# Selective scan: the opening of the first group of 512 positions, with four banks, one convolution on TensorE, and step sizes per block

## The edit

It concerns the first group only; elsewhere only semaphore counts are renumbered. The four projections go to four banks of their own (those of the drives and the weights, which are unused until then) in place of the two rotating ones. The convolution of block 2 is done by TensorE with four diagonal matrices (as in all later groups), the other three by VectorE as before. The 48 rows begin when the first half of u is there. The step sizes are computed per block of 512 columns, in place of both blocks at once, in another order of the functions; VectorE does the subtraction of one and the correction of the logarithm in combined instructions, and it writes the weight dt*u straight into PSUM in place of ScalarE's two copies. The first decay waits for block 0 alone.

```diff
+ON_PE, ON_DVE = 2, (0, 1, 3)
...
+        opening = lambda m: (drive + weight)[m]
...
             def dt_rest(i, h):
 
-                pool.wait_ge(S["one_off"], 2 * i + h + 1)
+                pool.wait_ge(S["one_off"], 2 * i + h)
                 g.tensor_tensor(out=flat(ex[:, :, :]), in0=half(dt, h), in1=flat(ex[:, :, :]), op=ALU.subtract).then_inc(S["rest_done"], 1)
 
...
+            def first_project(m):
+                pe.wait_ge(S["xT1_full"], DH)
+                for hh in range(DH):
+                    ins = t.matmul(opening(m)[:, :], w_in[:, hh, m * P:(m + 1) * P], xT1[:, hh, :], start=(hh == 0), stop=(hh == DH - 1))
+                ins.then_inc(S["opened"], 1)
...
                 pe.wait_ge(S["u_out"], MB * f + m + 1)
-                pe.wait_ge(taps_in[m], 16 * f)
+                if f == 0:
+                    pe.wait_ge(S["taps_made"], CONV * (m + 1))
+                else:
+                    pe.wait_ge(taps_in[m], 16 * f)
                 out = take("conv", f, m)
                 for k in range(CONV):
                     ins = t.matmul(out[:, :], tap_of(m, k), ubuf[:, m, k:k + GN], start=(k == 0), stop=(k == CONV - 1))
                 fill(ins, "conv", f, m)
 
             def rows(f):
-                pe.wait_ge(S["u_full"], 2 * (f + 1))
                 out = take("rows", f, 0)
                 for m in range(MB):
+                    if m % 2 == 0:
+                        pe.wait_ge(S["u_full"], 2 * f + m // 2 + 1)
                     ins = t.matmul(out[0:48, :], w_x[:, m, :], u_of(f, m), start=(m == 0), stop=(m == MB - 1))
                 fill(ins, "rows", f, 0)
...
             turn1(0, 0)
             turn1(0, 1)
             for m in range(MB):
-                project(0, m)
+                first_project(m)
+            conv(0, ON_PE)
             pe.wait_ge(S["diags"], MB)
             rows(0)
             steps(0, 0)
...
+            def first_projected(m):
+                act.wait_ge(S["opened"], m + 1)
+                out = opening(m)
+                a.activation(ubuf[:, m, CONV - 1:], out[:, :], ACT.Copy).then_inc(S["u_out"], 1)
+                if m != ON_PE:
                     a.activation(out[:, :], out[:, :], ACT.Identity, scale=conv_w[:, m, CONV - 1:CONV], bias=conv_b[:, m:m + 1])\
                      .then_inc(S["conv_in"], 1)
+
+            def first_convolved():
+                out = filled("conv", 0, ON_PE)
+                a.preload_act_table_set("silu_and_others")
+                act.wait_ge(S["first_taps"], 2)
+                a.activation(u_half(0, 0), flat(pre(0)[:, :, :]), ACT.Silu).then_inc(S["u_full"], 1)
+                a.activation(pre(1)[:, ON_PE - 2, :], out[:, :], ACT.Identity, bias=conv_b[:, ON_PE:ON_PE + 1]).then_inc(S["first_conv"], 1)
+                act.wait_ge(S["first_taps"], len(ON_DVE))
+                act.wait_ge(S["first_conv"], 1)
+                a.activation(u_half(0, 1), flat(pre(1)[:, :, :]), ACT.Silu).then_inc(S["u_full"], 1)
+                a.preload_act_table_set(LN_SET)
+
+            def first_steps(m):
+                out = filled("steps", 0, m)
+                act.wait_ge(S["u_full"], 2)
+                a.activation(ex[:, m, :], out[:, :], ACT.Abs, bias=dt_b[:, m:m + 1]).then_inc(S["first_abs"], 1)
+                act.wait_ge(S["first_abs"], m + 1)
+                a.activation(ex[:, m, :], ex[:, m, :], ACT.Exp, scale=-1.0).then_inc(S["first_ex"], 1)
+                act.wait_ge(S["first_ex"], m + 1)
+                a.activation(ln[:, m, :], ex[:, m, :], ACT.Identity, bias=1.0).then_inc(S["first_w"], 1)
+                act.wait_ge(S["first_w"], m + 1)
+                a.activation(dt[:, m, :], ln[:, m, :], ACT.Ln).then_inc(S["first_log"], 1)
+                a.activation(ramp[:, m, :], out[:, :], ACT.Relu, bias=dt_b[:, m:m + 1]).then_inc(S["dt_abs"], 1)
...
                 i, q = divmod(n, Q)
                 h, k = divmod(q, NS)
-                act.wait_ge(S["dt_done"], 2 * i + h + 1)
+                if n:
+                    act.wait_ge(S["dt_done"], 2 * i + h + 1)
                 since(act, "scan_done", 2 * n + 2 - DR)
                 for s in (2 * n, 2 * n + 1):
                     m = 2 * h + s % 2
+                    if n == 0:
+                        act.wait_ge(S["first_dt"] if s == 0 else S["dt_done"], 1)
                     a.activation(decay[s % DR][:, :], dt[:, m, :], ACT.Exp, scale=a_neg[:, m, k:k + 1]).then_inc(S["decay_done"], 1)
...
             turned1(0, 1)
             halos(0)
             for m in range(MB):
-                projected(0, m)
-            convolved(0)
+                first_projected(m)
+            first_convolved()
             rows_out(0)
-            steps_raw(0, 0)
-            steps_raw(0, 1)
-            steps_exp(0, 0)
+            first_steps(0)
+            first_steps(1)
             act.wait_ge(S["ln_one"], 1)
-            steps_log(0, 0)
             act.wait_ge(S["a_neg"], 1)
-            moves(0, 0)
             decays(0)
             decays(1)
             act.wait_ge(S["w_in"], LOADED)
...
             def first_tap(m, k):
 
-                b = TURN["project", 0, m][0]
+                at, sums_ = ON_DVE.index(m), opening(m)[:, :]
                 if k == 0:
-                    dve.wait_ge(S["conv_in"], m + 1)
+                    dve.wait_ge(S["conv_in"], at + 1)
                 else:
-                    dve.wait_ge(S["conv_step"], (CONV - 2) * m + k)
+                    dve.wait_ge(S["conv_step"], (CONV - 2) * at + k)
                 taps = lambda out: v.scalar_tensor_tensor(out=out, in0=ubuf[:, m, k:k + GN], scalar=conv_w[:, m, k:k + 1],
-                                                          in1=bank[b][:, :], op0=ALU.mult, op1=ALU.add)
+                                                          in1=sums_, op0=ALU.mult, op1=ALU.add)
                 if k < CONV - 2:
-                    taps(bank[b][:, :]).then_inc(S["conv_step"], 1)
+                    taps(sums_).then_inc(S["conv_step"], 1)
                 else:
-                    taps(pre(m // 2)[:, m % 2, :]).then_inc(S["conv_done"], 1)
+                    taps(pre(m // 2)[:, m % 2, :]).then_inc(S["first_taps"], 1)
...
+            def first_dt(m):
+
+                dve.wait_ge(S["first_w"], m + 1)
+                v.scalar_tensor_tensor(out=ex[:, m, :], in0=ln[:, m, :], scalar=neg_one[:, :], in1=ex[:, m, :], op0=ALU.add, op1=ALU.subtract)\
+                 .then_inc(S["first_rest"] if m == 0 else S["rest_done"], 1)
+                dve.wait_ge(S["first_log"], m + 1)
+                dve.wait_ge(S["first_rest"] if m == 0 else S["rest_done"], 1)
+                v.scalar_tensor_tensor(out=ln[:, m, :], in0=dt[:, m, :], scalar=ln_one[:, :], in1=ex[:, m, :], op0=ALU.add, op1=ALU.subtract)\
+                 .then_inc(S["first_log_full"] if m == 0 else S["log_full"], 1)
+                dve.wait_ge(S["dt_abs"], m + 1)
+                dve.wait_ge(S["first_log_full"] if m == 0 else S["log_full"], 1)
+                v.tensor_tensor(out=dt[:, m, :], in0=ramp[:, m, :], in1=ln[:, m, :], op=ALU.add).then_inc(S["first_dt"] if m == 0 else S["dt_done"], 1)
+                dve.wait_ge(S["first_dt"] if m == 0 else S["dt_done"], 1)
+                v.tensor_tensor(out=weight[m][:, :], in0=dt[:, m, :], in1=u[:, m, :], op=ALU.mult).then_inc(S["w_moved"], 1)
...
-            for m in range(MB):
+            for m in ON_DVE:
                 for k in range(CONV - 1):
                     first_tap(m, k)
-            first_dt()
+            dve.wait_ge(S["ln_one"], 1)
+            first_dt(0)
+            first_dt(1)
             drives(0)
...
```

More of the change, by code:

```diff
@@ L230, in bank_turns @@
     last = GROUPS - 1
-    order = [("turn1", 0, k) for k in range(DH)] + [("project", 0, m) for m in range(MB)] + [("rows", 0, 0), ("steps", 0, 0), ("steps", 0, 1)]
+    order = [("turn1", 0, k) for k in range(DH)] + [("conv", 0, ON_PE)] + [("rows", 0, 0), ("steps", 0, 0), ("steps", 0, 1)]
     for i in range(GROUPS):
@@ L241, in emptied @@
 def emptied(kind, i, k):
-    return {"turn1": ("xT1_full", DH * i + k + 1), "project": ("u_out" if i else "conv_done", MB * i + k + 1), "conv": ("conv_done", MB * i + k + 1), "rows": ("dbc_out", i + 1),
+    return {"turn1": ("xT1_full", DH * i + k + 1), "project": ("u_out", MB * i + k + 1), "conv": ("conv_done", MB * (i - 1) + k + 1) if i else ("first_conv", 1), "rows": ("dbc_out", i + 1),
             "steps": ("dt_abs", MB * i + k + 1), "back": ("back_out", GT * i + k + 1),
@@ L303, in mamba_phase @@
             "x_first", "x_rest", "w_first", "w_in", "a_exp", "ln_raw", "ln_one", "a_neg", "made", "diags", "stat3", "root_in1", "root_in2", "root_in3",
-            "squared1", "rstd1_done", "xs1_full", "xT1_full", "halo", "u_out", "conv_in", "conv_step", "taps_made", "taps_stored", "conv_done", "u_full", "b_step", "b_split",
```

(37 more changed lines are left out.)

## What the kernel has to compute

```python
x = _layernorm(x + mamba_and_mlp(x))
x = _layernorm(x + moe(x))
x = _layernorm(x + sliding_window_attention(x))
x = _layernorm(x + routed_attention(x))

# the first sublayer's scan part, on the rms-normed x
u, z = jnp.split(jnp.einsum('bld,ed->ble', x, in_proj_w), 2, axis=-1)      # 512 channels each
conv = causal_depthwise_conv(u, conv_w)                                     # 4 taps
u = jax.nn.silu(conv + conv_b)
dt, Bm, Cm = jnp.split(jnp.einsum('bld,ed->ble', u, x_proj_w), [16, 32], axis=-1)
dt = jax.nn.softplus(jnp.einsum('blr,dr->bld', dt, dt_proj_w) + dt_proj_b)
A = -jnp.exp(A_log)
def step(s, inp):
    d, u_i, b_i, c_i = inp
    s = s * jnp.exp(d[..., None] * A) + (d * u_i)[..., None] * b_i[:, None, :]   # 512 x 16 states
    return s, jnp.einsum('bdn,bn->bd', s, c_i)
y = (scan(step) + u * D_skip) * jax.nn.silu(z)
```

## Where the time went without the edit

| what | value |
|---|---|
| median of 3 runs | 2649.92 us (2640.98 to 2650.28) |
| profiled execution, its own time | 2650.08 us |
| span of the profile | 2648.4 us |
| mean granted TensorE clock | 0.922 of full |
| busy PE, DVE, ACT, POOL | 2297.1, 1957.9, 1516.6, 1331.2 us |
| scans on DVE (L1023, 512 of them) | 650.6 us, 1271 ns each |
| drives on DVE (L1010, 512 of them) | 357.3 us, 698 ns each |

### Profiler output for the unedited kernel

The page is one execution under the profiler, slowest core; times in us unless marked ns, Lnnn a source line. Parts: engine busy times, 40 slices in busy tenths (PEclk is TensorE's granted clock), DMA queues, the critical chain, the costliest instruction groups (busy, mean ns, idle before and its releaser), DMA issues. The chain is left out here.

```text
span 2648.4 us, 49130 instructions
## 1 busy us (share of the span) xinstructions
PE 2297.1 (87%) x17029; PEld 1608.1 (61%) x17029; DVE 1957.9 (74%) x4314; ACT 1516.6 (57%) x3370; POOL 1331.2 (50%) x1271
## 2 busy tenths in 40 slices
PE   4768798989898986879999978988986999899797
PEld 2546465656556564567777755655663777677555
DVE  4999999999999999246667656777766555566545
ACT  5667778777877875333333324554554666765522
POOL 1777778787868686243323223444455232331411
PEclk7859999989999997989999987999987999998898
DMA  5444444444444444020000134234302000000300
GB/s 177 149 135 148 133 150 130 148 130 151 130 151 126 155 132 133 20 76 1 1 1 1 24 75 72 54 63 73 62 2 74 15 19 22 18 21 15 113 15 9
DMA packets 139463, 206.76 MB, mean 78 GB/s; under 512 B 24481, under 2 KB 59426, under 8 KB 139090
## 3 DMA queue, kind: packets, MB, share of 16 engines
q1 hardware_dynamic: 137234, 200.73, 26.3%
q0 software_dynamic: 960, 2.62, 0.3%
q10 hardware_dynamic: 1024, 0.26, 0.1%
HBM read 161.29 MB, written 14.68 MB: 66 GB/s over the span
## 5 line engine op out<-in xcount | busy, mean ns | idle before, releaser
L423 POOL TENSOR_TENSOR ma_seen<-ma_state,ma_cs 128x1024 f32<-128x1024 f32 x256 | 603.2, 2360 | 276.4 <-DVE ma_state L1023 264.0
L1023 DVE TENSOR_TENSOR_SCAN ma_state<-ma_decay,ma_last,ma_drive 128x512 f32<-128x512 f32 x512 | 650.6, 1271 | 0.0
L1010 DVE TENSOR_TENSOR ma_drive<-ma_weight,ma_bs 128x512 f32<-128x512 f32 x512 | 357.3, 698 | 38.6 <-ACT ma_weight L857 6.5
L633 PEld LDWEIGHTS ma_acc<-ident,ma_seen 128*128 128x128 f32 x2048 | 256.4, 152 | 159.3 <-POOL ma_seen L423 95.7
L633 PE MATMUL ma_acc<-ident,ma_seen 128*128 128x128 f32 x2048 | 291.4, 293 | 69.4 <-POOL ma_seen L423 69.1
L867 ACT ACTIVATE ma_decay<-ma_dt,ma_a_neg 128x512 f32<-128x512 f32 x512 | 338.5, 710 | 0.1
L2084 ACT ACTIVATE sw_prob<-sw_turned 128x512 f32<-128x512 f32 (+1 forms) x256 | 135.5, 581 | 180.6 <-PE sw_turned L1974 158.8
L2146 DVE CUSTOM_DVE_ANT_0 sw_score<-sw_score,both_band 128x256 f32<-128x256 f32 (+1 forms) x512 | 197.7, 449 | 54.4 <-PE sw_score L1960 43.2
L104 POOL TENSOR_TENSOR moe_h_low<-both_V,light_wqkv 128x512 fp32r<-128x512 f32 x80 | 104.9, 1311 | 245.8 <-DVE light_wqkv L100 238.3
L1882 POOL TENSOR_SCALAR_AFFINE_SELECT sw_prob<-sw_prob 128x512 f32<-128x512 f32 x128 | 84.3, 659 | 214.9 <-ACT sw_prob L2084 214.9
L1606 DVE TENSOR_TENSOR both_V<-both_V,moe_up 128x512 f32<-128x512 f32 x80 | 55.0, 688 | 118.9 <-PE moe_up L1395 73.7
(11 more groups left out here) (573 smaller groups left out, 5749.1 us busy)
## 6 DMA issues: line engine op xcount, KB each, us to landing
ma_bs<-bc_rows SPq DMA_DIRECT2D x256, 256.0 KB, 3.3
ma_cs<-bc_rows SPq DMA_DIRECT2D x256, 256.0 KB, 3.3
ma_h<-kept_taps SPq DMA_DIRECT2D x28, 256.0 KB, 4.3
both_wide<-both_kh SPq DMA_DIRECT2D x28, 192.0 KB, 4.3
both_wide<-both_qh SPq DMA_DIRECT2D x20, 256.0 KB, 4.5
x_rows<-X SPq DMA_DIRECT2D x1, 4096.0 KB, 14.3
light_rows<-li_y SPq DMA_DIRECT2D x32, 128.0 KB, 1.7
out_dram<-li_o SPq DMA_DIRECT2D x32, 128.0 KB, 1.8
```

Source lines behind the costliest of these rows:

```text
L423: g.tensor_tensor(out=seen[n % RR][:, :, :], in0=state[n % SR][:, :, :], in1=each(cs[n % CR][:, :], 2), op=ALU.mult).then_inc(S["seen_full ...
L633: ins = t.matmul(accs(j, mm), seen[n % RR][:, mm, j * P:(j + 1) * P], K["ident"][:, :], is_transpose=True, start=False, stop=(last_ and j ...
L1010: v.tensor_tensor(out=drive[mm][:, :], in0=weight[mm][:, :], in1=bs[n % CR][:, :], op=ALU.mult).then_inc(S["drive_done"], 1)
L1023: v.tensor_tensor_scan(state[n % SR][:, mm, :], decay[s % DR][:, :], drive[mm][:, :], last[:, k, m:m + 1], ALU.mult, ALU.add).then_inc(S[" ...
```

## Expected

A serial chain through ScalarE, TensorE and VectorE bounds the kernel up to the first scan, VectorE behind it. Gains of 6.4 us up to the rows and some 4.7 us for step sizes make 11 us: 2639 us, range 2631 to 2646.

## Measured

Change in run time: -0.42%.

| | before | changed |
|---|---|---|
| median, 8 runs each | 2646.0 us (2640.98 to 2650.28) | 2636.23 us (2634.56 to 2644.05) |
| ratio, 95% interval | | 0.9958 [0.9941, 0.9975] |
| span of the profile | 2648.4 us | 2633.6 us |
| mean granted TensorE clock in the profile | 0.922 | 0.924 |

A forecast was written before the change was run, and what follows sets the result against it.

The forecast's parts named there:

- one for one: From the first scan: VectorE, busy 933.65 of 970 us, moves the whole phase earlier by nearly the scan's lead.
- one serial chain: Up to the first drive and scan: ScalarE, TensorE and VectorE work in sequence; shortening it gains 11 us.
- the first part: Opening up to the 48 rows: own banks, TensorE convolution and half-u start end them near 34 us, gaining 6.4 us.
- this step: Row matmuls: after 2.5 us idle the higher clock holds, ending near 34 us; 4 us gained if it drops.
- The second part: Step sizes to first drive: about 8 us in place of 12.7, gaining some 4.7 us.
- The table load ahead of the first Silu: Between the convolutions and the first Silu: a load of 1.28 us.
- The counter-case: Later phases: lower clock or worse DMA overlap eats the 11 us and more, near 2665 us; chance of slower 0.03.

## Looking back

### Why the prediction was right

**The main cause.** The kernel is faster because the first scan starts 10.9 us earlier (45.23 in place of 56.10 us), and VectorE, busy 934 of the 970 us from 60 to 1030 us, passes that on one for one: the last of 512 scans starts 11.2 us earlier. In all eight profiles, whose first scans start between 45.2 and 58.8 us, the scans take 1018.0 to 1020.9 us from the first start to the last. By the medians of 8 runs the kernel is 9.8 us shorter, 2636.23 against 2646.0 us, and the interval of the ratio (0.9941 to 0.9975) holds 10.9 us. In a second comparison, among runs of a mean granted clock of 0.922 to 0.925, it is 10.2 us shorter (9 runs against 8). With 15 VectorE multiplications, whose results nothing uses (10.8 us), put ahead of the first drive, the scans of one profiled execution fell within 1 us of those before, and that execution took 2648.1 us against 2650.08 us of the profiled one before: the gain was gone. Over many runs that delay cost more than 10.8 us (see what stays open).

**The two parts add.** The forecast treated the way to the first drive as one serial chain and took 6.4 us up to the 48 rows and 4.7 us for the step sizes and the weight off it. They measured 6.41 us (the copy of the rows moved from 40.41 to 34.00 us) and 4.45 us (from that copy to the first drive 14.48 us became 10.03). With only the four banks, the convolution of block 2 on TensorE and the rows in halves, the first drive came at 48.58 us; with only the step sizes per block and the weight written by VectorE, at 50.98 us; it was 54.89 us before and 44.03 with both. This is shown for the first drive. In the time, the kernel without the new step sizes did not get faster (ratio 1.0002 [0.9976, 1.0028]), and the one with them alone had 0.998 [0.9954, 1.0007].

**Where the first part comes from.** The row matmuls start 3.91 us earlier: the projections no longer wait for banks that VectorE's taps hold, and the rows begin on half of u. By the two timelines the first Silu starts 3.00 us earlier (29.16 in place of 32.16 us) and the rows follow its start after 1.20 in place of 2.11 us, since they no longer wait for the second Silu; that is the other 0.91. That VectorE does nine taps and not twelve isn't needed for it: with all twelve on VectorE, in four banks, the rows started at 29.22 us, earlier still than 30.36. No run takes banks and half rows apart. They also take 3.60 in place of 6.11 us, which is the clock: after 7.06 us of idle TensorE's granted clock was at 0.50 (1.2 GHz), after 2.52 us it stayed at 1.00 (2.4 GHz). The prediction expected that and gave 4 us in place of 6.4 as the gain of this part if the clock fell. The clock did hold in four of the five profiles of kernels whose code up to the rows is that of the changed kernel; in the fifth, with the same instructions and the same 2.52 us of idle, it fell during the rows, which took 5.30 us. So this step was right with some luck. After 3.79 us of idle, with all convolutions on VectorE, it was down when the rows began. The Trainium skill, "TensorE: Matmul & The Clock Gate", section "Part 1: The HAM clock gate (the 'warmup' mystery)", says that the clock has these two levels, and that the number of slow matmuls until it rises after a kernel's start is run-variable for the same kernel. The traces agree: in the same five profiles the first eight projection matmuls took 5.18 to 6.65 us, slow ones 0.85 us and quick ones 0.43 us apart.

**The second part was slightly too large in the forecast** (4.7 against 4.45 us): from the first step-size instruction to the first drive it was put at about 8 us, and it took 8.23. With 11 us taken from the 2649.92 us that the first three runs of before gave, the forecast time was 2639 us; in 8 runs before is at 2646.0 us and the changed kernel at 2636.23. The forecast gain of 11 us is 1.2 us above that of the medians; the time came out only 2.8 us too high because it was taken from a median of before that was itself 3.9 us above that of 8 runs. The table load ahead of the first Silu was taken from the row of before and measured 1.28 us again. The Trainium skill, "ScalarE: Activation LUTs", section "What ACT_TABLE_LOAD costs", states about 1283 ns for the load itself, and the trace agrees. The same section of the Trainium skill adds a drain of about 1380 ns to every switch, and there the trace differs: the load ended at 29.14 us and the Silu began at 29.16 us, the second Silu ended at 31.94 us and the next load began at 31.95 us.

**The counter-case did not come, but its mechanism is real.** The prediction named later phases at a lower clock or with a worse overlap of DMA as the way to a slower kernel, near 2665 us. In the changed kernel that did not happen. The sliding-window attention, which the change does not touch, took 423.4 us at a granted clock of 0.93 in the changed kernel and 441.4 us at 0.87 in one with the first drive delayed, so it can hide or double a gain of 10 us in a single run. The two profiled spans differ by 14.8 us and not 10.9 mostly because this stage was 5.7 us shorter (423.4 against 429.1 us). That such shifts also hid the gain of the kernel without the new step sizes, first drive 6.31 us earlier and ratio 1.0002 [0.9976, 1.0028], is not shown: at equal mean clock it was still only 1.0 us faster than before (6 runs against 15).

**What stays open.** The kernel with the 10.8 us of multiplications ahead of the first drive was slower than before, where it should have been equal (medians 2662.91 and 2651.95 us against 2648.05 and 2644.39): 10 of its 22 runs had a mean granted clock of 0.918 or less, against 6 of 54 of the kernel before beside them and 1 of 20 of the changed kernel. At equal mean clock it is still 13.0 us behind the changed kernel. Whether the moment at which the later stages start shifts these odds, or something else in that kernel, no run here tells apart. In the eight profiles the sliding-window attention took 423.4 to 424.6 us in the three that reached it by 1557.5 us and 425.1 to 441.4 us in the five that reached it later. Some of the measured 9.8 us can therefore be such odds; the comparison at equal clock (10.2 us) can't show them, since it takes them out.

### What to carry to other kernels

Before a long stage whose bounding engine is full (here 96% of 970 us), the serial preparation of its first step is on that stage's path, microsecond for microsecond: look there for banks that two engines pass to and fro, for whole-tensor instructions that could be halved so that the next engine starts, and for copies that the producer could write in place. Read such a change off the moment at which the stage starts, not off a profiled span, where untouched stages moved by more than the gain, and say of the whole time only what many runs bear out. When a handover leaves TensorE idle, count the idle twice: once as time, and once as the slower matmuls that may follow it.

### What the runs showed of the hardware that was not expected

- Identical instructions up to the rows gave row matmuls of 3.60 us in four profiles and of 5.30 us in one, and the last two projections started between 20.32 and 21.80 us. The copy of the rows, with the same instructions ahead of it, came at 33.52 to 36.69 us, so the opening differs by 3.2 us from run to run, with the pace of TensorE's matmuls. The rows show it as granted clock (0.63 in the slow profile from 31 to 33 us, 1.00 in the changed kernel); for the first projections the profile gives 1.00 from 15 to 19 us although they came 0.85 us apart, the pace that goes with 0.50 in the rows.
- The kernel before lay between 2640.98 and 2650.28 us in 8 runs, between 2636.65 and 2667.54 us in 31 others, and between 2638.54 and 2661.32 us in 23 more. The runs largely order themselves by their mean granted clock: of these 23, the shortest has 2638.54 us at 0.929, the longest 2661.32 us at 0.913.
- The stage behind did not bring in what another lost: with the sliding window 18 us longer (441.4 against 423.4 us), the end of the span is later by as much, while VectorE's busy time in it is equal to 0.4 us.
